# Values of four heads at once from stored weight parts, a mask in the maximum, and probabilities scaled tile by tile

**Profile.** The page is one execution under the profiler, slowest core; times in us unless marked ns, Lnnn a source line. Parts: engine busy times, 40 slices in busy tenths (PEclk is TensorE's granted clock), DMA queues, the critical chain, the costliest instruction groups (busy, mean ns, idle before and its releaser), DMA issues. The chain is left out here.

```text
span 2112.2 us, 33120 instructions
## 1 busy us (share of the span) xinstructions
PE 1895.6 (90%) x9338; PEld 1530.3 (72%) x9338; DVE 1382.7 (65%) x3763; ACT 1038.3 (49%) x2457; POOL 694.8 (33%) x1056
## 2 busy tenths in 40 slices
PE   7666589999899989998999988999899988999898
PEld 6555467778777777777777776777677776777787
DVE  5999964444999965443899984442799995444311
ACT  2766534542666544541576653553366653554211
POOL 0544514330443414430244432331133441333022
PEclk9877789999999999999999999999999999999999
DMA  4222221101222202101222212110132222110164
GB/s 135 75 94 72 100 65 38 39 21 53 89 100 93 95 21 77 37 30 48 72 95 88 90 44 80 37 38 7 58 120 88 88 81 67 38 42 15 58 218 156
DMA packets 75842, 151.22 MB, mean 72 GB/s; under 512 B 9328, under 2 KB 36720, under 8 KB 75696
## 3 DMA queue, kind: packets, MB, share of 16 engines
q1 hardware_dynamic: 64752, 139.03, 20.2%
q10 hardware_dynamic: 10944, 10.50, 1.6%
HBM read 134.16 MB, written 15.34 MB: 71 GB/s over the span
## 5 line engine op out<-in xcount | busy, mean ns | idle before, releaser
L547 PE MATMUL bank<-tT_hi,wgu 128*128 128x512 f32 x800 | 290.1, 422 | 19.8 <-ACT act_g L565 10.3
L1235 DVE BATCH_NORM_STATS2 bn_True<-r_True 128x6 f32<-128x512 f32 x432 | 269.1, 693 | 3.2 <-ACT r_True L1082 3.2
L850 POOL TENSOR_SCALAR r_True<-R_True,tau_True 128x256 f32<-128x256 f32 x432 | 197.0, 475 | 179.9 <-DVE tau_True L1262 179.9
L1509 POOL TENSOR_SCALAR prob_rest<-prob_rest,rinv_rest 128x128 f32<-128x128 f32 x192 | 136.5, 726 | 294.5 <-DVE rinv_rest L1687 294.5
L530 POOL TENSOR_TENSOR act_g<-act_g,cwB 128x512 f32<-128x512 f32 x88 | 112.1, 1274 | 345.8 <-ACT act_g L565 345.8
L1082 ACT ACTIVATE r_True<-R_True,neg_tau_True 128x256 f32<-128x256 f32 x432 | 179.4, 498 | 89.4 <-DVE tau_True L1262 89.4
L905 PE MATMUL bank<-fold_G,wT_True 128*128 128x256 f32 x768 | 176.1, 382 | 26.5 <-ACT R_True L1071 17.0
L547 PEld LDWEIGHTS bank<-tT_hi,wgu 128*128 128x128 f32 x800 | 153.1, 191 | 60.1 <-DVE hidden L573 12.9
L1071 ACT ACTIVATE R_True<-bank,one_less_max_True 128x256 f32<-128x256 f32 x288 | 111.8, 471 | 162.3 <-DVE one_less_max_True L1215 162.3
L557 PE MATMUL bank<-wd,hidden 128*128 128x256 f32 x800 | 190.1, 381 | 1.2 <-DVE hidden L573 1.2
L905 PEld LDWEIGHTS bank<-fold_G,wT_True 128*128 128x128 f32 x768 | 143.1, 190 | 52.4 <-ACT R_True L1071 22.2
(11 more groups left out here) (269 smaller groups left out, 3958.1 us busy)
## 6 DMA issues: line engine op xcount, KB each, us to landing
wgu<-wgu_split SPq DMA_DIRECT2D x100, 512.0 KB, 3.4
wqkv_rest<-in_wqkv SPq DMA_DIRECT2D x45, 384.0 KB, 3.1
wgu_split<-parts SPq DMA_DIRECT2D x25, 512.0 KB, 2.9
wd<-in_wd SPq DMA_DIRECT2D x100, 128.0 KB, 3.4
cwB<-cw_dram SPq DMA_DIRECT2D x32, 256.0 KB, 3.9
whole<-in_wgu SPq DMA_DIRECT2D x25, 256.0 KB, 3.3
wo_rest<-in_wo ACTq DMA_DIRECT2D x3, 2048.0 KB, 10.8
wqkv_first<-in_wqkv SPq DMA_DIRECT2D x15, 384.0 KB, 3.0
```

The costliest lines, as they stand in the source:

```text
L547: last = pe.matmul(self.ps[bank[which]][:, :], self.wgu[:, n % BUFS, w, which, c, :], t[:, c, :], start=(i == 0), stop=(i == len(terms) - 1))
L850: last = pool.tensor_scalar(r[:, i, j, e, :], R[:, pair[i], j, e, :], BIG, tau[:, i, 2 * j + e:2 * j + e + 1], ALU.min, ALU.max)
L1235: dve.bn_stats(bn[:, k % 2, i, j, :], r[:, i, j, :, :].rearrange("p e n -> p n e")).then_inc(m.stats_done, 1)
L1509: pool.tensor_scalar(prob[:, t, 0:w], prob[:, t, 0:w], rinv[:, t:t + 1], 1.0, ALU.mult, ALU.mult).then_inc(m.prob_ready, 1)
```

**Starting point.**

| what | value |
|---|---|
| time, median of 3 runs | 2115.86 us |
| profiled execution, its own time | 2114.01 us |
| its span in the profile | 2112.2 us |
| busy: TensorE matmul / weight load | 1895.6 us (90%) / 1530.3 us (72%) |
| busy: VectorE / ScalarE / GpSimd | 1382.7 (65%) / 1038.3 (49%) / 694.8 us (33%) |
| GpSimd, one 128x512 product of the experts (L530), mean | 1274 ns |
| GpSimd, one 128x256 sweep operation (L850), mean of 432 | 475 ns |

**Computes.**

```python
h = rmsnorm(x, ln1_w)                       # x: 4 x 512 x 256
q = (h @ wq).reshape(b, s, 16, 128)
k = (h @ wk).reshape(b, s, 16, 128)
v = (h @ wv).reshape(b, s, 16, 128)
scores = jnp.einsum('bqhd,bkhd->bhqk', q, k) / np.sqrt(128)
scores = jnp.where(causal, scores, -1000000000.0)
attn = jax.nn.softmax(scores, axis=-1)
ao = jnp.einsum('bhqk,bkhd->bqhd', attn, v).reshape(b, s, 16 * 128) @ wo
x = x + ao
...
# then router, top 6 of 16 experts, and a shared expert
```

**Patch.** Queries' and keys' weights of all heads and the values' weights, for four heads together, are split into two parts by the same `Split` in the first memory stage (49 units instead of 25, two units to a slot), stored in DRAM, and loaded from there by every causal stage. Values are made from rounded parts for four heads at once. The mask matmul goes; the scores are kept negated, and VectorE takes a minimum over scores plus a mask tile, writing the masked scores back. Reciprocals and scaling go tile by tile. The loops over heads are unrolled. Head 0 no longer has full-precision products.

```diff
+GROUP = 4
+PART = DC * 2 * P
+V_FROM = H
+GU_FROM = V_FROM + H // GROUP * DC
+UNITS = GU_FROM + CH
...
+def load_head(sp, m, h, dst):
+    sp.dma_start(dst[:, :, :, :, :].rearrange("p s w c n -> p (s w c n)").bitcast(F32), m.halves[h]).then_inc(m.w_in[h % 2], 16)
...
 class Split:
     def sync(self, sp):
         m = self.m
-        load_first(sp, m, self.io, 0)
-        for n in range(CH + 2):
+        for n in range(UNITS + 2):
             if n >= 2:
                 sp.wait_ge(m.split_done, n - 1)
-                sp.dma_start(m.wgu_split[n - 2], ...
+                sp.dma_start(m.halves[n - 2], ...
-            if n < CH:
-                sp.dma_start(self.whole[:, n % 2, :], self.io["wgu"][n]).then_inc(m.whole_in[n % 2], 16)
+            if n < UNITS:
+                sp.dma_start(self.whole[:, n % 2, :], self.io["units"][n]).then_inc(m.whole_in[n % 2], 16)
+        sp.wait_ge(m.split_stored[0], 16 * len(range(0, UNITS, 2)))
+        sp.wait_ge(m.split_stored[1], 16 * len(range(1, UNITS, 2)))
+        load_first(sp, m, 0)
...
             def chunk(n):
                 if beside and OWN <= n < CH:
                     experts.weigh(pool, n)
-                if not beside and 0 <= n < CH:
-                    split.part(pool, n)
+                if not beside:
+                    for unit in range(2 * n, min(2 * n + 2, UNITS)):
+                        split.part(pool, unit)
...
+        def v_made(h):
+            return 0 if h < 0 else min(TB + h, H)
+        VALUE_BANKS = (6, 7, 4, 6)
...
+            load_v(0)
+            load_head(sp, m, 1, w_odd)
+            for h in range(H - 2):
+                sp.wait_ge(m.qk_done, b * (2 * H) + 2 * (h + 1))
+                load_head(sp, m, h + 2, w_head[h % 2])
...
             def scale(h):
-                pool.wait_ge(m.rinv_ready, b * H + (h + 1))
-                pool.nop(nofuse=True)
                 for t in range(TB):
                     w = (t + 1) * P
+                    pool.wait_ge(m.rinv_ready, b * (H * TB) + (h * TB + t + 1))
+                    pool.nop(nofuse=True)
                     pool.tensor_scalar(prob[:, t, 0:w], prob[:, t, 0:w], rinv[:, t:t + 1], 1.0, ALU.mult, ALU.mult).then_inc(m.prob_ready, 1)
-            def rest(h, e):
-                pool.wait_ge(m.w_hi_ready, b * (H - 1) + h)
-                pool.tensor_tensor(w_lo[:, e, :, :, :], wqkv[:, e, 0:2, :, :], w_hi[:, e, :, :, :].bitcast(F32), ALU.subtract).then_inc(m.w_lo_ready, 1)
...
+            def values(b, h, n, bank):
+                group, t = n // GROUP, n % GROUP
+                pe.wait_ge(m.wv_in, b * (16 * (H // GROUP)) + 16 * (group + 1))
...
+                terms = [(states, part, c) for c in range(DC) for states, part in ((hT_hi, 0), (hT_hi, 1), (hT_lo, 0))]
+                for k, (states, part, c) in enumerate(terms):
+                    last = pe.matmul(ps[bank][:, :], states[:, c, t * P:(t + 1) * P], wv[:, c, part, :], start=(k == 0), stop=(k == len(terms) - 1))
+                last.then_inc(m.v_done, 1)
...
-                    pe.matmul(ps[t][:, 0:(t + 1) * P], qT[:, t * P:(t + 1) * P], kT[:, 0:(t + 1) * P], start=True, stop=False)
-                    pe.matmul(ps[t][:, t * P:(t + 1) * P], ident_bf[:, :], mask_bf[:, :], start=False, stop=True).then_inc(m.scores_done, 1)
+                    pe.matmul(ps[t][:, 0:(t + 1) * P], qT[:, t * P:(t + 1) * P], kT[:, 0:(t + 1) * P], start=True, stop=True).then_inc(m.scores_done, 1)
...
+            def head(b, h):
+                queries_keys(b, h)
+                if h == 0:
+                    scores(b, h)
+                    for n, bank in enumerate(VALUE_BANKS):
+                        values(b, h, n, bank)
+                else:
+                    if v_made(h) > v_made(h - 1):
+                        values(b, h, v_made(h) - 1, 4)
                     transpose_prob(b, h - 1)
+                    scores(b, h)
+                    attend(b, h - 1)
...
+            def maximum(b, h, t):
+                dve.wait_ge(m.scores_done, (b * H + h) * TB + (t + 1))
+                dve.nop(nofuse=True)
+                dve.tensor_tensor_reduce(out=ps[t][:, 0:(t + 1) * P], in0=ps[t][:, 0:(t + 1) * P], in1=mask[:, S - (t + 1) * P:S],
+                                         scale=1.0, scalar=3e38, op0=ALU.add, op1=ALU.min, accum_out=nmax[:, t:t + 1]).then_inc(m.max_ready, 1)
...
+            def head(b, h):
                 g = b * H + h
-                dve.wait_ge(m.qkv_done, g * 3 + (6 + 3))
-                dve.tensor_copy(v[:, e, :, :], ps[4][:, :].rearrange("p (t d) -> p t d", t=TB)).then_inc(m.v_saved, 1)
-                if not first:
+                if h > 0:
+                    if v_made(h) > v_made(h - 1):
+                        save_v(v_made(h) - 1)
                     save_prob(b, h - 1)
                 for t in range(TB):
-                    dve.wait_ge(m.scores_done, g * TB + (t + 1))
-                    dve.tensor_reduce(nmax[:, t:t + 1], ps[t][:, 0:(t + 1) * P], op=ALU.max, axis=AX.X, negate=True).then_inc(m.max_ready, 1)
-                dve.wait_ge(m.exp_done, g * TB + 2 * TB)
-                dve.reciprocal(rinv[:, :], rowsum[:, :]).then_inc(m.rinv_ready, 1)
-                if not last:
-                    split(b, h + 2, e, next_idx)
+                    maximum(b, h, t)
+                if h == 0:
+                    save_v(0)
+                for t in range(TB):
+                    dve.wait_ge(m.exp_done, g * TB + (TB + t + 1))
+                    dve.reciprocal(rinv[:, t:t + 1], rowsum[:, t:t + 1]).then_inc(m.rinv_ready, 1)
```

More of the change, by code:

```diff
@@ L44 @@
 BUFS = 3
+V_FROM = H
+GU_FROM = V_FROM + H // GROUP * DC
+UNITS = GU_FROM + CH
+HALF_LOADS = H // 2
 LOADS = tuple(len(range(k, CH, BUFS)) for k in range(BUFS))
@@ L272, in _ @@
         def _(pe):
-            pe.wait_ge(const_step, 3)
+            pe.wait_ge(const_step, 2)
             for c in range(NC):
@@ L328, in shared @@
     m.cwT = tile("cwT", [E, S])
-    m.xn, m.hT, m.first_w = tile("xn", [P, TB, D]), tile("hT", [P, DC, S]), tile("first_w", [P, 3, DC, HD])
+    m.xn, m.hT, m.first_w = tile("xn", [P, TB, D]), tile("hT", [P, DC, S]), tile("first_w", [P, 2, 2, DC, HD], F32R)
     m.bn, m.mv = tile("bn_x", [P, TB, 6]), tile("mv_x", [P, TB, 2])
@@ L386, in _, with load_first @@
         def _(dve):
-            dve.sem_inc(m.v_saved, 1)
             dve.sem_inc(m.pT_dve_saved, 1)
             dve.sem_inc(m.hidden_ready, 2)
-def load_first(sp, m, io, b):
+def load_head(sp, m, h, dst):
+    sp.dma_start(dst[:, :, :, :, :].rearrange("p s w c n -> p (s w c n)").bitcast(F32), m.halves[h]).then_inc(m.w_in[h % 2], 16)
+def load_first(sp, m, b):
     if isinstance(b, int) and b == B:
         return
-    sp.wait_ge(m.qkv_done, b * (3 * H) + 6)
-    sp.dma_start(m.first_w[:, :, :, :], io["wqkv"][0]).then_inc(m.first_w_in, 16)
+    if not (isinstance(b, int) and b == 0):
+        sp.wait_ge(m.qk_done, b * (2 * H))
+        sp.nop(nofuse=True)
+    load_head(sp, m, 0, m.first_w)
 def spread(dve, m, of, lo, hi, step_done, steps, i):
@@ L502, in sync @@
         router.load_gate(sp)
-        load_first(sp, m, self.io, b + 1)
-        sp.wait_ge(m.split_stored[0], 16 * len(range(0, CH, 2)))
-        sp.wait_ge(m.split_stored[1], 16 * len(range(1, CH, 2)))
+        load_first(sp, m, b + 1)
         for n in range(BUFS):
@@ L1471, in causal_attention @@
         tile = lambda n, s, d=F32: ctx.enter_context(nc.sbuf_tensor(f"{n}_{where}", s, d))
-        ident, _, ident_bf, mask_bf = consts
+        ident = consts[0]
+        mask = tile("mask", [P, S])
         wo = tile("wo", [P, H, D])
-        wqkv = tile("wqkv", [P, 2, 3, DC, HD])
-        w_hi, w_lo = tile("w_hi", [P, 2, 2, DC, HD], F32R), tile("w_lo", [P, 2, 2, DC, HD], F32R)
+        w_odd = tile("w_odd", [P, 2, 2, DC, HD], F32R)
+        w_head = (m.first_w, w_odd)
+        wv = tile("wv", [P, DC, 2, GROUP * HD], F32R)
         hT_hi, hT_lo = tile("hT_hi", [P, DC, S], F32R), tile("hT_lo", [P, DC, S], F32R)
-        w_mid = tile("w_mid", [P, 2, DC, HD])
-        hT, first_w = m.hT, m.first_w
+        hT = m.hT
         qT = tile("qT", [P, S])
         kT = tile("kT", [P, S])
-        v = tile("v", [P, 2, TB, HD])
+        v = tile("v", [P, 2, TB, GROUP * HD])
         prob = tile("prob", [P, TB, S])
@@ L1493, in _, with load_v @@
         def _(sp):
[L1494 to L1500, removed]
+            def load_v(group):
+                at = V_FROM + group * DC
+                sp.dma_start(wv[:, :, :, :].rearrange("p c s n -> p c (s n)").bitcast(F32),
+                             m.halves[at:at + DC].rearrange("c p n -> p c n")).then_inc(m.wv_in, 16)
+            load_v(0)
[3 more added lines that the diff above has]
+                load_head(sp, m, h + 2, w_head[h % 2])
+                made = v_made(h)
+                if made % GROUP == 0 and made < H and made > v_made(h - 1):
+                    sp.wait_ge(m.v_done, b * H + made)
+                    load_v(made // GROUP)
+                if h == 0:
```

(126 more changed lines are left out.)

59 lines of the change are left out of this document (16 added, 43 removed).

**Effect.** The edit saved 1.1% of the run time.

The changed kernel takes 2092.24 us (median of 4 runs, 2091.27 to 2093.11) against 2115.64 us (four runs of the kernel before, 2114.92 to 2116.83): a ratio of 0.9889 (95% interval 0.9872 to 0.9906), 23.4 us less. The profiled execution took 2092.79 us, its span is 2091.0 us. The kernel before, timed again beside each group of experiments, took 2114.8 to 2116.1 us, so their times can be set beside 2092.24.

The account below looks back on a forecast made before the run. The prediction took TensorE to bound the causal stage and VectorE the first memory stage. From 2115.9 us it took 68 off and added 14, about 2062, shaded to 2064 us, range 2042 to 2094.

Parts of the forecast that it names:

- 68 us less in the causal stages: Causal stages: cheaper values and no mask matmuls take 17 us off per batch, 68 us for four batches.
- 14 given back: Losses: about 8 us for head 0's waits in four batches, plus 6 us for GpSimd's splitting in the first memory stage.
- Heads 1 to 12 fall by about 1.0 us, heads 13 to 15 by 2.3: Causal heads on TensorE: rounded value tiles (1.33 us, none in heads 13 to 15) replace 1.90 us; scores fall to 2.16.
- Head 0 grows by about 2.2, and 2 more for its waits: Head 0: four value tiles and rounded queries and keys add 2.2 us; waiting for states and weights adds 2 per batch.
- Most of the 24 extra units fits into GpSimd's waits; I take 6 us: First memory stage: GpSimd, busy 72.76 of 150 us, splits 49 units instead of 25 mostly while waiting; 6 us lost.
- The strongest case that the prediction made against itself: First memory stage: extra units delay GpSimd's sweeps, 40 to 50 us; heads gain almost nothing; about 2140 us (slower: chance 0.07).
- No other engine takes over: Causal heads: TensorE stays the limit; GpSimd's scaling ended 1.5 us ahead of the transposes, VectorE loses the weight splitting.
- Scaling the probabilities tile by tile: Causal heads, GpSimd: starting the scaling tile by tile gives back some of what the shorter wait takes; no separate size.

**Why the prediction was right in sign and wrong in size.**

The main cause of the gain: TensorE is the limit in every causal head and got less to do, 9.52 us per head instead of 10.39 and 8.16 in the last three. The mask matmuls are the larger part of what was gained: with them put back, and VectorE reducing without a mask, the kernel took 2119.4 us, 27.2 more and slightly slower than before the change. In the profiled executions the four causal stages, with what follows each, became 39 us shorter, and the first memory stage gave back 18 us: 21 in the spans, 23.4 in the medians. The prediction said 68 us less in the causal stages, 14 given back, and shaded the sum to 2064 us; 2092.2 us lies within the range, but the gain is less than half of what was forecast.

The main cause of the shortfall: the 24 extra units that GpSimd splits in the first memory stage cost 18 us instead of 6, because VectorE's small operations stood still while GpSimd's split operations ran. With the arithmetic of these 24 units left out and four buffers for the units, all the bytes still moved and the kernel took 2074.3 us; with their arithmetic and the same four buffers it took 2094.2 us. Of some 33 us missed in the profiled executions (54 less forecast, 21 measured), 12 lie there, 11 in head 1 of the four batches, 6 in the heads behind it and 5 to 6 in the stages that follow the causal ones; head 0 gave 3 us back.

- "Heads 1 to 12 fall by about 1.0 us, heads 13 to 15 by 2.3": right for all but head 1. Measured 0.87 and 2.23. The value tile took 1.36 us (1.33 forecast), scores with attention 4.31 (4.32), the transposes 0.1 more than before.
- "Head 0 grows by about 2.2, and 2 more for its waits": near in sum, partly by luck; in batch 1 it grew from 9.82 to 13.51 us, by 3.7 us. No row stood behind these two figures, and the reason was off: queries and keys took 6.01 us instead of 2.65. TensorE makes them at the lower of its two clock levels, 1.2 GHz (granted 0.60 on average over these 6.01 us, 1.00 over the rest of the head), a 512-column matmul then taking 0.43 us instead of 0.22, and then waits 0.77 us for the saved keys. The value weights of the first group were there in time.
- Missing: head 1 grew from 11.02 to 12.29 us instead of falling. There is one buffer for the value weights, so the second load waits for head 0's last value tile, and TensorE waits 2.4 us for the load. With the later tiles made one head later the kernel took 2077.3 us, 14.9 less, about 11 of it in the heads. This is the larger step missed in the causal stage.
- By these changes the causal heads of batch 1 lost 11.3 us (15 forecast, with the waits of head 0). The starts of the causal stages lie only 8.7 to 9.8 us closer, though: up to 2.6 us per batch are lost behind the heads. In batch 1, from the second group of output projection matmuls to the next causal stage, TensorE did the same 1338 matmuls and was busy longer, at a lower granted clock (0.99 before, 0.97 after); why the clock was lower stays open (window, length, busy us and instructions of PE, PEld, DVE, ACT, POOL, granted clock, DMA share, GB/s; before, then after):

```profile
968.66:1283.66 315.00, 281.11 (x1338) 235.43 (x1338) 258.12 (x765) 167.56 (x394) 97.14 (x170) 0.99 0.23 75
966.48:1284.07 317.59, 283.68 (x1338) 236.94 (x1338) 258.63 (x766) 168.29 (x396) 97.49 (x171) 0.97 0.23 74
```

- "Most of the 24 extra units fits into GpSimd's waits; I take 6 us": this is the step that failed most; it was 18 us (16 to 18 in the traces of the four kernels that have the same first memory stage). The waits were there (GpSimd waited 115 us for VectorE's thresholds before, 77 us after), and VectorE never waited for GpSimd's sweeps. What the step left out is that an idle slot on GpSimd isn't free for VectorE: while GpSimd's split operation ran, VectorE's small operations did not finish. They lie on the chain that sets the stage's length, and VectorE's busy time there rose from 229.7 to 248.4 us with the same instructions, its idle time staying at 32. With split arithmetic in 25 of the 49 units, one per slot, and the loads early enough, it was 228.6 us. The strongest case that the prediction made against itself, all 40 to 50 us of the extra units on VectorE's chain, named this stage; it had GpSimd late with its sweeps, which the trace does not show.
- "No other engine takes over" in the heads: right. Scaling the probabilities tile by tile was put down as a help; with one reciprocal and the scaling after it, as before the change, the time was the same, 2092.1 us.

On the step that failed, the Trainium skill has a rule. "SBUF — State Buffer", in "Who interferes with whom", says that VectorE and GpSimd share one port pair as an exclusive lock, which a VectorE operation needs if it has two SBUF inputs and GpSimd reads SBUF, or if it runs in a two-port mode, as a TENSOR_SCALAR can. The trace agrees: the stretched operations are TENSOR_SCALARs and operations with two inputs, nearly all end with an operation of GpSimd's, and the batch statistics keep their 687 ns. With memsets in place of the arithmetic of the 24 units, the eight stretched operations that ended with a memset were all TENSOR_SCALARs (one group of them took 887 ns on average), and a two-input operation took 237 ns, 238 without them.

**What to carry to other kernels.**

Before work is moved to an idle engine, ask which instructions of the engine that sets the pace will run beside it, and whether the two can. Here 25 units of 1.9 us of GpSimd work, one to a slot and with early loads, left the stage at its length, and 24 more, a second to each slot, made it 18 us longer, 0.8 us per unit. Such a loss shows as longer instructions and not as gaps, so compare the mean time of the same instructions before and after. A run that leaves work out should leave the rest where it stood: taking out the first 24 units moved the other 25, and only the run that kept one per slot with early loads told arithmetic and transfers apart.

**What the runs showed of the hardware.**

The standing still goes both ways. In the causal stage before, VectorE's weight splitting ran as GpSimd began to scale (852.00 and 852.02 us in one head), and the small scalings, which come first, took longer than the large, 581 ns for 384 columns and 686 for 512 (groups by form, 820 to 945 us in batch 1, before and after):

```profile
L1509 POOL TENSOR_SCALAR prob_rest<-prob_rest,rinv_rest 128x256 f32<-128x256 f32 x12 | 10.9, 905 | 0.0
L1509 POOL TENSOR_SCALAR prob_rest<-prob_rest,rinv_rest 128x128 f32<-128x128 f32 x12 | 9.8, 819 | 74.5 <-DVE rinv_rest L1687 74.5
```

```profile
L1525 POOL TENSOR_SCALAR prob_rest<-prob_rest,rinv_rest 128x256 f32<-128x256 f32 x13 | 6.3, 484 | 0.0
L1525 POOL TENSOR_SCALAR prob_rest<-prob_rest,rinv_rest 128x128 f32<-128x128 f32 x13 | 4.9, 377 | 100.1 <-DVE rinv_rest L1708 100.1
```

With the splitting gone they take 377 and 484 ns instead of 819 and 905. It is the splitting and not the scaling tile by tile: with one reciprocal and the scaling after it they took 388 and 487 ns. It shortened a chain that set nothing.
